# A written-out order of steps for the fill, the change of stage and the drain of two two-stage blocks

### Which function is being tuned?

```python
x = _layernorm(x + _L0_attn_ref(x, ...))              # causal attention, 16 heads, squared softplus in place of exp
x = _layernorm(x + _L0_xattn_ref(x, ctx_1024, mask))  # cross attention with rotary embedding, softmax
x = _layernorm(x + _L0_ffn_ref(x, ...))               # 16 experts, 4 chosen per token
x = _layernorm(x + _L1_attn_ref(x, ...))              # attention through low-rank latents, 8 heads
x = _layernorm(x + _L1_xattn_ref(x, ctx_1024, ctx_1024, ...))  # cross attention with biases
x = _layernorm(x + _L1_ffn_ref(x, ...))               # gated feed-forward with quantisation
...
p = jax.nn.softplus(scores)
p = p * p
p = p * causal
attn = p / (jnp.sum(p, axis=-1, keepdims=True) + 1e-09)
```

### Which lines change?

For both blocks and for each engine the steps of the fill, of the change of stage and of the drain are now listed one by one, in an order of their own per engine; only the loops of ten tiles still run by slot. In the change of stage, steps of the second stage (`b.`) stand between steps of the first (`a.`). The order and the phases inside the causal loop are other ones as well; the loops of the cross and the latent stage keep theirs. At the first change of stage, the wait of the second stage's scores asks for one softplus tile fewer for its first tile. The load of the context waits for the projection too. The lists of GpSimd, ScalarE and VectorE are left out below; so are the added lines that hand the steps out by name.

```diff
 PAIRS = (NT - PEEL) // 2
 
 
-def run_slots(eng, first, second, lead):
-
-
-
-    for s in range(PEEL):
-        first(s, s % 2)
+def steady(eng, slot):
+
+
+
     with eng.Fori(0, PAIRS) as i:
         for j in range(2):
-            first(i * 2 + (PEEL + j), (PEEL + j) % 2)
-    for s in range(PEEL + lead):
-        first(NT + s, s % 2)
-        if s >= lead:
-            second(s - lead, (s - lead) % 2)
-    with eng.Fori(0, PAIRS) as i:
-        for j in range(2):
-            second(i * 2 + (PEEL + j), (PEEL + j) % 2)
-    for s in range(NT, SLOTS):
-        second(s, s % 2)
+            slot(i * 2 + (PEEL + j), (PEEL + j) % 2)
 
...
         if with_context:
+            wait(sp, s["qk_psum"], t - 1)
             wait(sp, s["v_psum"], t - 1)
...
-                run(square1, 2), run(add_bias, 3), run(moving, 0), run(stationary, 0)
+                run(stationary, 0), run(moving, 0), run(add_bias, 1), run(square1, 1)
...
-                run(scores, 1), run(turn, 0), run(turn_outputs, 3), run(project, 0), run(outputs1, 2)
-                run(project_outputs, 3), run(outputs0, 2), run(values, 0)
+                run(outputs0, 3), run(outputs1, 3), run(project_outputs, 4), run(turn, 0), run(scores, 1)
+                run(project, 0), run(values, 0), run(turn_outputs, 3)
...
-                run(log_variance, 4), run(rstd, 4), run(copy_turned, 0), run(square0, 2), run(copy_outputs, 3)
-                run(copy_qk, 0), run(exponential1, 1), run(exponential0, 1), run(log_one_plus1, 1), run(log_one_plus0, 1)
-                run(copy_values, 0)
+                run(copy_values, 1), run(exponential1, 2), run(copy_turned, 0), run(log_one_plus1, 2), run(square0, 2)
+                run(log_variance, 4), run(rstd, 4), run(copy_qk, 0), run(exponential0, 1), run(copy_outputs, 3)
+                run(log_one_plus0, 1)
...
-                run(softplus0, 1), run(apply, 3), run(clamp1, 0), run(clamp0, 0), run(residual, 2)
-                run(statistics, 2), run(denominators, 1), run(variance, 2), run(reciprocals, 1), run(softplus1, 0)
-                run(normalise, 1)
+                run(softplus1, 1), run(clamp0, 0), run(apply, 3), run(clamp1, 0), run(denominators, 1)
+                run(reciprocals, 1), run(residual, 2), run(normalise, 1), run(statistics, 2), run(softplus0, 0)
+                run(variance, 2)
...
     @block.tensor
     def _(pe):
-        run_slots(pe, one.pe(pe), two.pe(pe), lead[1])
+        programs[1](pe, one, two)
...
+def causal_cross_on_pe(pe, one, two):
+    a_slot, a = one.pe(pe)
+    b_slot, b = two.pe(pe)
+
+    a.turn(0, 0), a.project(0, 0), a.values(0, 0), a.turn(1, 1), a.values(1, 1), a.scores(0, 0), a.turn(2, 0), a.project(1, 1)
+    a.values(2, 0), a.project(2, 0), a.scores(1, 1), a.outputs0(0, 0), a.outputs1(0, 0), a.turn(3, 1), a.scores(2, 0), a.project(3, 1)
+    a.values(3, 1), a.turn_outputs(0, 0), a.outputs0(1, 1), a.outputs1(1, 1), a.project_outputs(0, 0), a.scores(3, 1), a.turn(4, 0)
+    a.turn_outputs(1, 1), a.project(4, 0), a.outputs0(2, 0), a.outputs1(2, 0), a.values(4, 0), a.project_outputs(1, 1), a.scores(4, 0)
+    a.turn(5, 1), a.turn_outputs(2, 0), a.project(5, 1), a.values(5, 1)
+    steady(pe, a_slot)
+
+    a.outputs0(13, 1), a.outputs1(13, 1), a.project_outputs(12, 0), a.scores(15, 1), b.turn(0, 0), a.outputs0(14, 0)
+    a.turn_outputs(13, 1), a.outputs1(14, 0), a.project_outputs(13, 1), b.values(0, 0), b.project(0, 0), b.turn(1, 1)
+    a.turn_outputs(14, 0), a.outputs0(15, 1), b.project(1, 1), a.project_outputs(14, 0), a.outputs1(15, 1), b.values(1, 1)
+    b.scores(0, 0), a.turn_outputs(15, 1), b.turn(2, 0), b.values(2, 0), a.project_outputs(15, 1), b.turn_probs0(0, 0), b.scores(1, 1)
...
+    steady(pe, b_slot)
+
+    b.turn_probs0(14, 0), b.project_outputs(12, 0), b.scores(15, 1), b.turn_probs1(14, 0), b.turn_outputs(13, 1), b.outputs1(14, 0)
+    b.outputs0(14, 0), b.project_outputs(13, 1), b.turn_probs1(15, 1), b.turn_probs0(15, 1), b.turn_outputs(14, 0), b.outputs1(15, 1)
+    b.outputs0(15, 1), b.project_outputs(14, 0), b.turn_outputs(15, 1), b.project_outputs(15, 1)
...
+def latent_cross_on_pe(pe, one, two):
+    a_slot, a = one.pe(pe)
+    b_slot, b = two.pe(pe)
+
...
+    steady(pe, a_slot)
+
+    a.outputs(13, 1), a.queries0(15, 1), a.queries1(15, 1), a.turn_outputs(13, 1), a.turn_probs(14, 0), a.scores(15, 1)
+    a.project_outputs(13, 1), b.turn(0, 0), a.outputs(14, 0), b.values(0, 0), a.turn_probs(15, 1), a.turn_outputs(14, 0)
+    b.project(0, 0), b.turn(1, 1), a.project_outputs(14, 0), a.outputs(15, 1), b.values(1, 1), b.project(1, 1), a.turn_outputs(15, 1)
+    b.scores(0, 0), b.turn(2, 0), a.project_outputs(15, 1), b.project(2, 0), b.scores(1, 1), b.turn_probs0(0, 0), b.turn_probs1(0, 0)
+    b.values(2, 0), b.outputs0(0, 0), b.outputs1(0, 0), b.scores(2, 0), b.turn(3, 1), b.turn_probs1(1, 1), b.project(3, 1)
...
+    steady(pe, b_slot)
...
-            "scores": [(s1[f"soft_done{b}"].sem, lambda t: NT) for b in range(SB)],
-            "turn_probs": [(s1[f"soft_done{b}"].sem, lambda t: NT) for b in range(SB)],
+            "scores": [(s1[f"soft_done{r}"].sem, lambda t: NT - 1 + t) for r in range(2)],
+            "turn_probs": [(s1[f"soft_done{r}"].sem, lambda t: NT) for r in range(2)],
```

More of the change, by code:

```diff
@@ L288, in slot @@
                 run(stationary, 1), run(add_bias, 3), run(rope_sum, 0), run(moving, 0)
-        return slot
+        steps = Names()
+        steps.stationary, steps.moving, steps.add_bias, steps.square1, steps.rope_sum, steps.key_mask = stationary, moving, add_bias, square1, rope_sum, key_mask
+        return slot, steps
     def on_pe(pe):
@@ L415, in slot @@
                 run(values, 0), run(outputs0, 2), run(outputs1, 2), run(turn_outputs, 3), run(turn_probs0, 1)
-        return slot
+        steps = Names()
+        steps.outputs0, steps.outputs1, steps.project_outputs, steps.turn, steps.scores, steps.project = outputs0, outputs1, project_outputs, turn, scores, project
+        steps.values, steps.turn_outputs, steps.turn_probs0, steps.turn_probs1 = values, turn_outputs, turn_probs0, turn_probs1
+        return slot, steps
     def on_act(act):
@@ L512, in slot @@
                 run(exponential0, 1), run(copy_values, 0), run(copy_outputs, 3), run(rstd, 4)
-        return slot
+        steps = Names()
+        steps.copy_values, steps.exponential1, steps.copy_turned, steps.log_one_plus1, steps.square0, steps.log_variance = copy_values, exponential1, copy_turned, log_one_plus1, square0, log_variance
+        steps.rstd, steps.copy_qk, steps.exponential0, steps.copy_outputs, steps.log_one_plus0, steps.copy_probs0 = rstd, copy_qk, exponential0, copy_outputs, log_one_plus0, copy_probs0
+        steps.copy_probs1 = copy_probs1
+        return slot, steps
     def on_dve(dve):
@@ L656, in slot @@
             run(add_bias, 1)
-        return slot
+        steps = Names()
+        steps.add_bias = add_bias
+        return slot, steps
     def on_pe(pe):
@@ L743, in slot @@
             run(turn_probs, 2), run(low_rank, 0), run(scores, 1), run(project_outputs, 3)
-        return slot
+        steps = Names()
+        steps.outputs, steps.queries0, steps.turn, steps.queries1, steps.turn_outputs, steps.turn_probs = outputs, queries0, turn, queries1, turn_outputs, turn_probs
+        steps.low_rank, steps.scores, steps.project_outputs = low_rank, scores, project_outputs
+        return slot, steps
     def on_act(act):
@@ L805, in slot @@
             run(copy_features, 0), run(rstd, 4), run(copy_latents, 0), run(copy_queries0, 0)
-        return slot
+        steps = Names()
+        steps.exponential, steps.copy_turned, steps.copy_queries1, steps.log_variance, steps.copy_outputs, steps.copy_features = exponential, copy_turned, copy_queries1, log_variance, copy_outputs, copy_features
+        steps.rstd, steps.copy_latents, steps.copy_queries0 = rstd, copy_latents, copy_queries0
+        return slot, steps
     def on_dve(dve):
@@ L901, in marks, with two_stages @@
     return of_first, of_second
-def two_stages(nc, m, ctx, s, one, two, lead, loads):
+def two_stages(nc, m, ctx, s, one, two, programs, loads):
     block = ctx.enter_context(nc.Block())
@@ L920, in _ @@
         m.stages.zero_spent(pool)
-        run_slots(pool, one.pool(pool), two.pool(pool), lead[0])
+        programs[0](pool, one, two)
     @block.tensor
     def _(pe):
-        run_slots(pe, one.pe(pe), two.pe(pe), lead[1])
+        programs[1](pe, one, two)
     @block.scalar
@@ L929, in _ @@
         act.preload_act_table_set("natural_log_exp_and_others")
-        run_slots(act, one.act(act), two.act(act), lead[2])
+        programs[2](act, one, two)
     @block.vector
     def _(dve):
-        run_slots(dve, one.dve(dve), two.dve(dve), lead[3])
+        programs[3](dve, one, two)
 def small_buffers(nc, m, ctx, prefix):
@@ L946, in small_buffers, with causal_cross_on_pool @@
     m.soft = sb("soft", [P, 2, 512])
+def causal_cross_on_pool(pool, one, two):
```

(157 more changed lines are left out.)

17 lines of the change are left out of this document (13 added, 4 removed).

### What does the profiler show before the change?

One profiled execution on the slowest core, in us unless ns is written; L12 is line 12 of the kernel. 1 busy time (PEld: TensorE's weight loads), 2 busy tenths in 40 slices (PEclk: granted clock), 3 DMA queues, 4 the chain that ended last, 5 costly groups with the idle time before them and its releaser, 6 DMA issues. The chain is left out here.

```text
span 628.6 us, 16980 instructions
## 1 busy us (share of the span) xinstructions
PE 516.6 (82%) x5938; PEld 416.1 (66%) x5945; DVE 432.2 (69%) x1090; ACT 325.6 (52%) x811; POOL 190.6 (30%) x262
## 2 busy tenths in 40 slices
PE   3889996899999697799969999996899998691055
PEld 2777775688787574476658888875788787430045
DVE  3488884487878469545554556564688888679997
ACT  2588883355656441233225454541555656578824
POOL 2466652343434103456520000002344543000000
PEclk9999995699999778899979999995899999896579
DMA  4430000000000000000000000000000000000002
GB/s 128 150 133 14 13 13 14 18 20 26 21 21 4 3 0 2 0 2 0 1 10 14 11 14 8 17 0 14 23 25 24 21 17 2 2 0 1 0 1 67
DMA packets 17857, 13.33 MB, mean 21 GB/s; under 512 B 1618, under 2 KB 17042, under 8 KB 17812
## 3 DMA queue, kind: packets, MB, share of 16 engines
q1 hardware_dynamic: 17812, 12.74, 6.7%
HBM read 8.01 MB, written 1.05 MB: 14 GB/s over the span
## 5 line engine op out<-in xcount | busy, mean ns | idle before, releaser
L1208 POOL TENSOR_TENSOR e_hid<-e_gated,e_relu 128x512 f32<-128x512 f32 x32 | 40.6, 1267 | 53.5 <-DVE e_gated L1323 51.3
L1084 PEld LDWEIGHTS bank<-body_sb,e_hid 128*128 128x128 f32 x288 | 38.1, 198 | 21.4 <-issue 13.4
L530 DVE TENSOR_REDUCE rowmax<-bank 128x8 f32<-128x512 f32 x64 | 43.9, 685 | 9.2 <-PE bank L353 9.2
L1185 ACT ACTIVATE e_relu<-bank 128x512 f32<-128x512 f32 x36 | 21.5, 597 | 53.2 <-PE bank L1062 44.1
L139 POOL TENSOR_TENSOR xb<-X,made_bias 128x128 f32<-128x128 f32 x32 | 14.5, 454 | 103.2 <-DVE r L149 92.6
L1323 DVE TENSOR_TENSOR e_gated<-e_relu,bank 128x512 f32<-128x512 f32 x32 | 22.0, 686 | 33.1 <-PE bank L1072 21.3
L1084 PE MATMUL bank<-body_sb,e_hid 128*128 128x128 f32 x288 | 39.4, 283 | 2.3 <-DVE r L1295 1.8
L1062 PE MATMUL bank<-e_xTc,body_sb 128*128 128x512 f32 x72 | 38.6, 619 | 0.8 <-DVE e_gated L1323 0.5
L353 PEld LDWEIGHTS bank<-a_mov,a_stat 64*128 64x128 f32 x512 | 38.3, 210 | 1.1
L353 PE MATMUL bank<-a_mov,a_stat 64*128 64x128 f32 x512 | 38.1, 294 | 0.0
L682 PE MATMUL bank<-f,l_score 128*128 128x128 f32 x256 | 36.3, 291 | 0.5 <-ACT f L759 0.5
(11 more groups left out here) (252 smaller groups left out, 1429.3 us busy)
## 6 DMA issues: line engine op xcount, KB each, us to landing
xs<-X SPq DMA_DIRECT2D x56, 64.0 KB, 1.8
body_sb<-in_body SPq DMA_DIRECT2D x3, 954.0 KB, 5.2
kvT<-in_ctxT SPq DMA_DIRECT2D x32, 64.0 KB, 1.9
out<-X SPq DMA_DIRECT2D x4, 256.0 KB, 2.3
body_sb<-in_body SPq DMA_DIRECT2D x1, 953.5 KB, 5.0
X<-in_x SPq DMA_DIRECT2D x1, 896.0 KB, 7.1
mid_sb<-in_mid SPq DMA_DIRECT2D x1, 448.0 KB, 3.4
head_sb<-in_head SPq DMA_DIRECT2D x1, 422.0 KB, 3.4
```

The costliest lines, as they stand in the source:

```text
L530: nc.vector.tensor_reduce(m.rowmax[:, r, :], psS[r][:, :].rearrange("p (x k) -> p x k", k=T), AX.X, ALU.max).then_inc(s[f"max_done{r}"].se ...
L1084: mm = nc.tensor.matmul(psY[:, t * D:(t + 1) * D], m.hid[:, n % DEEP, t * P:(t + 1) * P], w2, start=(j == 0 and t == 0), stop=(j == MM - 1 ...
L1208: nc.gpsimd.tensor_tensor(m.hid[:, n % DEEP, :], a, m.relu[:, n % DEEP, :], ALU.mult).then_inc(s["hid_ready"], 1)
```

### How long did it take before?

| what | value |
|---|---|
| time, median of 3 runs | 630.5 us (629.23 to 632.21) |
| the profiled execution's own time | 630.45 us |
| its span | 628.6 us |
| TensorE matmuls busy | 516.6 us (82%) |
| VectorE busy | 432.2 us (69%) |
| ScalarE busy | 325.6 us (52%) |
| GpSimd busy | 190.6 us (30%) |
| mean granted TensorE clock | 0.914 |

### Did it help?

Faster: a run takes 4.9% less time than it did.

The kernel after takes 599.2 us (median of four runs, 597.72 to 603.56) against 631.36 us for the kernel before on the same chips. The ratio is 0.9507, with a 95% interval of 0.9479 to 0.9536. The profiled execution took 597.72 us, with a span of 595.9 us and a mean granted TensorE clock of 0.947 (before: 628.6 us and 0.914).

The account below looks back on a forecast made before the run. The loops keep TensorE nearly full; the stretches between stages lose time to dependency waits and a fallen clock. Gains of 8, 5, 2 and 3 us sum to 18, so 630.5 less 18 is 612.5 us, range 602 to 624.

Parts of the forecast that it names:

- The first change gives back 8 us: At 96 to 128 us, between causal and cross scores, 16.1 us are lost; half of that, 8 us, comes back.
- The second change gives back 5 us: At 416 to 448 us, 14.1 us are lost; a serial chain of 17.16 us remains, so 5 us come back.
- The loss has two halves: At the changes of stage, 16.1 and 14.1 us go to TensorE's idle time on dependencies and its fallen clock.
- The causal loop gives 2 us: TensorE idles 5.4 of 56 us there; spreading each tile over more slots gives 2 us, despite a shared softplus buffer.
- Fills and drains give 3 us: Pipeline starts and ends are mostly serial chains, with TensorE busy 1.08 of 4 us in one; 3 us in all.
- The first scores need one tile fewer finished: At the first change, loosened waits let the new stage's first scores start one tile earlier; no size of its own.
- The way to the other side: Early-placed instructions hold up the old tail, changes give nothing, causal loop 2.8 us slower: 633.5 us; chance of slower 0.06.

### Why was the prediction wrong?

The prediction said 612.5 us with a range of 602 to 624; the kernel took 599.2 us. The direction and the place were right, and so was the reading that waits and a fallen clock cost the time there. What failed is two terms of the sum, the two changes of stage: they were put at 8 and 5 us, and they gave 13.8 and 11.6 us.

The main cause of the measured outcome is the new order of steps in the two changes of stage. With them put back into the old slot order, and everything else left new, the kernel took 625.5 us in place of 599.2. In the traces, from the last scores of the old stage to the sixth of the new one, the changes took 52.22 and 48.49 us before and take 38.43 and 36.86 after, 25.4 us less.

- *The first change gives back 8 us, half of what was lost there.* It gave 13.8 us. The share of one half had nothing behind it. The steps could have been followed: in the old order the turn of the first cross tile stood behind the tail of the causal stage, and it needs nothing of that tail. With the old order and the clock held up by added matmuls, that turn starts 10.33 us after the last causal scores; in the new order it starts 1.22 us after them. From there to the first cross scores the chain takes about 8 us in either order.
- *The second change gives back 5 us, because the projection still waits for the last latent tile's probabilities and so a serial chain remains.* It gave 11.6 us. The wait is there, but the projection starts 4.83 us after the last latent scores, where it started 10.29 us after them before, and the first cross scores follow 9.78 us after them, in place of 17.16. The chain from the turn of the first cross tile to its scores does remain, at 8.15 us (7.71 before); the prediction in effect counted the time that this turn stood behind the old stage's tail as part of the chain.
- *The loss has two halves, idle time and the fallen clock.* Both are real, but no gain was worked out for the clock by itself, and it came back whole: TensorE's clock is 1.00 through both changes after, while it was 0.77 and 0.82 on average before. With the old slot order and matmuls added only to keep the clock up, the kernel took 617.7 us in place of 625.5, so the clock by itself is worth about 7.8 us, or somewhat more if the added matmuls held anything up. Most of that lies in the five tiles behind the first new scores (6.2 of 7.6 us in the traces), which the prediction's reasons did not look at. The other 18.5 us up to 599.2 come with the order; in the traces 16.2 of them lie in the changes of stage. TensorE's busy time alone would have misled the other way: between the run in slot order and the kernel after it fell by 15.4 us for the same matmuls, and the clock was worth about half of that.
- *The causal loop gives 2 us.* From the sixth to the last scores it gave 1.55 us; the period of a tile went from 4.93 to 4.78 us. That the size was about right is in part luck: the term was taken from TensorE's idle time, and that did not shrink (4.60 us before, 4.89 us after between these scores). ScalarE is now busy for 44.83 of the 47.76 us, so with this work on ScalarE little is left there.
- *Fills and drains give 3 us.* In the traces the stretches that hold them gave 6.4 us, 3.6 of them in the causal fill. Much of that is chance: three more runs with the very same fill took 26.3, 26.7 and 28.2 us for it, against 25.3 in the profile after and 28.8 before. In the slowest of them the third scores still ran at the longer time, as in the kernel before, and there the new fill is only 0.7 us shorter.
- *The first scores need one tile fewer finished.* This was named as a cause, and it is none: with the old wait put back the gap between the last causal and the first cross scores was 9.89 us in place of 9.90.
- *The way to the other side, steps held up behind others and a causal loop slower by 2.8 us,* did not come about. Its sum is also off by a little: 630.5 and 2.8 us are 633.3 us, not 633.5.

### What carries over to other kernels?

Where two pipelined stages follow each other, ask for the first step of the new stage which operand it really needs, and count how long it stands behind the old stage's tail in its engine's program order. Here nearly all of that time came back: with the clock up in both orders, at the first change, the new stage's first turn came 9.1 us sooner and its first scores 8.3 us sooner. Where TensorE's clock falls in such a place, do not read what it costs off the busy time: a few matmuls without a purpose that keep the clock up show how much of it lies on the path, here about 7.6 us where the busy time had grown by 15.4 us.

### What did the runs show of the hardware?

TensorE's clock fell at the first change although no single wait was long. In the kernel before, the longest idle stretch of TensorE there was 1.86 us. It was busy for 3.31 of the 4 us from 91 to 95 at a clock of 1.00, and for 2.00 of the 4 us from 95 to 99, in which the clock fell. The clock was 0.50 in every window of 4 us from 99 to 119 us, with TensorE between 2.35 and 3.63 of 4 us busy by the longer matmuls:

```profile
91.00:95.00 4.00, 3.31 (x60) 2.80 (x60) 3.86 (x12) 3.59 (x11) 1.61 (x3) 1.00 0.06 16
...
95.00:99.00 4.00, 2.00 (x26) 1.81 (x26) 2.16 (x6) 2.08 (x6) 1.87 (x3) 0.80 0.00 0
99.00:103.00 4.00, 2.58 (x29) 2.08 (x27) 1.65 (x7) 0.68 (x3) 0.00 (x0) 0.50 0.00 0
103.00:107.00 4.00, 3.00 (x18) 2.29 (x16) 1.65 (x7) 0.65 (x3) 0.06 (x1) 0.50 0.07 20
107.00:111.00 4.00, 3.16 (x15) 2.62 (x17) 1.40 (x5) 0.86 (x4) 2.50 (x4) 0.50 0.12 33
111.00:115.00 4.00, 2.35 (x25) 1.97 (x23) 2.56 (x6) 0.91 (x3) 2.57 (x4) 0.50 0.06 16
115.00:119.00 4.00, 3.63 (x17) 2.92 (x19) 0.74 (x3) 1.45 (x4) 0.00 (x0) 0.50 0.06 16
```

With the slot order kept and matmuls added it stayed at 1.00. The Trainium skill, "TensorE: Matmul & The Clock Gate", section "What's actually happening", says that "the default state is throttled, and activity releases the throttle"; the runs agree, since matmuls without a use kept the clock at 1.00 in the order in which it had been 0.50.

The moment of the fall differs between executions of the same order. At the second change the clock fell between 424 and 428 us in the kernel before, 5 to 9 us after the last latent scores; with the slot order put back it fell between 428 and 432 us, 13 to 17 us after them. The change took 48.49 us in the one and 46.42 us in the other.

The granted clock of the records is not to be trusted at the start. In the kernel before it reads 1.00 from 24 to 28 us, but the scores there take 1.92 us, as they do at 0.50 (110.67 us), against 1.05 us later:

```profile
24.00:28.00 4.00, 4.00 (x56) 3.80 (x56) 1.76 (x5) 2.78 (x7) 2.80 (x4) 1.00 0.75 248
...
26.51 1.92 PE L353 MATMUL bank<-a_mov,a_stat 64*128 64x128 f32 x16
...
32.39 1.05 PE L353 MATMUL bank<-a_mov,a_stat 64*128 64x128 f32 x16
```

In the kernel after the second scores already run at the shorter time:

```profile
13.80 1.92 PE L345 MATMUL bank<-a_mov,a_stat 64*128 64x128 f32 x16
...
19.75 1.07 PE L345 MATMUL bank<-a_mov,a_stat 64*128 64x128 f32 x16
```

In the run with the old wait put back, whose fill is the same code, the third scores at 25.23 us still took 1.91 us, and the fill took 28.15 us in place of 25.26. So the moment at which the matmuls reach the shorter time differs between executions of the same code, and in four of them the fill differed by up to 2.9 us. What decides it was not tried. The same page of the Trainium skill, section "Seeing it yourself", warns that the records of clock events have been seen to be unreliable; this case agrees, with 1.00 on record beside scores of 1.92 us.
